# Three edits to a four-layer graph network kernel: barriers without POOL's drain, one gather group moved, one layer's normalisation moved from DVE to ACT

### What is the reference?

```python
def _layernorm(x, axis=-1, eps=1e-05):
    m = jnp.mean(x, axis=axis, keepdims=True)
    v = jnp.var(x, axis=axis, keepdims=True)
    return (x - m) / jnp.sqrt(v + eps)
...
    h = jnp.maximum(_layernorm(x, axis=-1), 0.0)
    x = x + _L0_gnn_ref(h, edge_attr_32, edge_index, ...)
    h = jnp.maximum(_layernorm(x, axis=-1), 0.0)
    x = x + _L1_gnn_ref(h, src, dst, edge_type_32, ...)
    h = jnp.maximum(_layernorm(x, axis=-1), 0.0)
    x = x + _L2_gnn_ref(h, src, dst, 50000)
    h = jnp.maximum(_layernorm(x, axis=-1), 0.0)
    x = x + _L3_gnn_ref(h, src, dst, 50000, ...)
```

### Which lines change?

- All six blocks pass `no_gpsimd_drain=True`: the barrier at the end of a block has no drain of POOL.
- `EARLY` goes from 37 to 36: the gathers of group 36 (8 indirect DMAs) are issued in `layer0` instead of `dense`.
- In layer 1, DVE's row sum, centring, sum of squares and scaling go. ACT now does, for each of the four tiles of a group, a Copy with `accum_out` (row sum) and a Square with `scale=8, bias=-sum/8` and `accum_out` (sum of squares), each waiting for the one before; then one Sqrt, and a Relu with a scale and a bias per partition, which writes both copies of the normalised rows at once. DVE keeps a reciprocal and gets a 128x4 product (`offset`). ACT's order becomes statistics, types, scaling, and its loop is unrolled over the 49 groups.

```diff
-EARLY = 37
+EARLY = 36
 LATE_TILES = (EG - EARLY) * TG
...
-        with nc.Block() as block:
+        with nc.Block(no_gpsimd_drain=True) as block:
...
         types = sb("l1_types", [P, 2, WIDE, GS])
-        cen = sb("l1_cen", [P, TG, D])
         h1 = sb("l1_h1", [P, 2, TG, 2, D])
-        squares = sb("l1_squares", [P, TG, D])
-        stats = k.bank[7][:, 0:TG]
-        roots = sb("l1_roots", [P, TG])
-        inverse = k.bank[7][:, TG:2 * TG]
+        unused = sb("l1_unused", [P, 2, D])
+        shift = sb("l1_shift", [P, 2, TG])
+        sums = sb("l1_sums", [P, 2, TG])
+        roots = sb("l1_roots", [P, 2, TG])
+        inverse = sb("l1_inverse", [P, 2, TG])
+        offset = sb("l1_offset", [P, 2, TG])
         z = sb("l1_z", [P, 2, WIDE, GS])
         agg = sb("l1_agg", [P, 2, GS])
         part = k.bank[6][:, 0:TG * D].rearrange("p (t d) -> p t d", d=D)
...
-        ln, sq_done, rooted, inverted = sem("l1_ln"), sem("l1_sq_done"), sem("l1_rooted"), sem("l1_inverted")
-        turned, doubled = sem("l1_turned"), sem("l1_doubled")
+        summed, shifted, squared, rooted, inverted = (
+            sem("l1_" + n) for n in ("summed", "shifted", "squared", "rooted", "inverted"))
+        turned, doubled, eps_made = sem("l1_turned"), sem("l1_doubled"), sem("l1_eps_made")
+        eps = sb("l1_eps", [P, 1])
...
+                vec.memset(eps[:, :], LN_EPS).then_inc(eps_made, 1)
...
 
                     now, done = r.within(EG), (r - 3).within(EG)
                     g = r
-                    n = g.n * 4
-                    if now:
-                        vec.wait_ge(gathered[g.buf], (g.half + 1) * (TG * 16))
-                        vec.tensor_reduce(stats[:, :], xs(g), AX.X, ALU.add).then_inc(ln, 1)
                     mask(r - 1, 0)
-                    if now:
-                        vec.wait_ge(ln, n + 1)
-                        vec.scalar_tensor_tensor(out=cen[:, :, :], in0=xs(r), scalar=float(D),
-                                                 in1=stats[:, :].unsqueeze(2).to_broadcast([P, TG, D]),
-                                                 op0=ALU.mult, op1=ALU.subtract).then_inc(ln, 1)
                     mask(r - 1, 1)
                     if now:
-                        vec.wait_ge(sq_done, g.n + 1)
-                        vec.tensor_reduce(roots[:, :], squares[:, :, :], AX.X, ALU.add).then_inc(ln, 1)
+                        vec.wait_ge(rooted, g.n + 1)
+                        vec.reciprocal(inverse[:, g.buf, :], roots[:, g.buf, :]).then_inc(inverted, 1)
+                        vec.wait_ge(inverted, g.n * 2 + 1)
+                        vec.scalar_tensor_tensor(out=offset[:, g.buf, :], in0=shift[:, g.buf, :], scalar=0.125, in1=inverse[:, g.buf, :],
+                                                 op0=ALU.mult, op1=ALU.mult).then_inc(inverted, 1)
                     g = r - 2
                     if g.within(EG):
                         vec.wait_ge(z_used, (g.n + 1) * PAIRS)
@@ -1361,44 +1360,52 @@
                                           k.inv_deg1[:, bass.ds(g.n * TG, TG)].unsqueeze(2).to_broadcast([P, TG, D]),
                                           ALU.mult).then_inc(updated, 1)
                     mask(r - 1, 2)
-                    if now:
-                        vec.wait_ge(rooted, r.n + 1)
-                        vec.reciprocal(inverse[:, :], roots[:, :]).then_inc(inverted, 1)
                     if done:
                         vec.wait_ge(updated, m + 1)
                         own = k.x_dst[:, bass.ds(g.n * TG, TG), :]
                         vec.tensor_tensor(own, part[:, :, :], own, ALU.add).then_inc(updated, 1)
-                    if now:
-                        vec.wait_ge(inverted, r.n + 1)
-                        if r.from_second():
-                            vec.wait_ge(turned, (r - 2).n + 1)
-                        scale_rows(vec, ln, cen[:, :, :], inverse[:, :], h1[:, r.buf, :, 0, :])
                     mask(r - 1, 3)
 
                 rounds(vec, EG, 3, step)
 
             @block.scalar
             def _(act):
-                def step(r):
-                    g = r
-                    if g.within(EG):
-                        act.wait_ge(types_in[g.buf], (g.half + 1) * 16)
-                        if g.from_second():
-                            act.wait_ge(z_made, (g - 1).n * MASKS)
-                        for n in range(1, WIDE):
-                            act.activation(types[:, g.buf, n, :], types[:, g.buf, 0, :], ACT.Copy,
-                                           bias=float(-2 * n)).then_inc(types_shifted, 1)
-                    if g.within(EG):
-                        act.wait_ge(ln, g.n * 4 + 2)
-                        act.activation(squares[:, :, :], cen[:, :, :], ACT.Square, scale=0.125).then_inc(sq_done, 1)
-                    g = r
-                    if g.within(EG):
-                        act.wait_ge(ln, g.n * 4 + 3)
-                        act.activation(roots[:, :], roots[:, :], ACT.Sqrt, bias=k.eps_col[:, 0:1]).then_inc(rooted, 1)
-                        act.wait_ge(ln, g.n * 4 + 4)
-                        act.activation(h1[:, g.buf, :, 1, :], h1[:, g.buf, :, 0, :], ACT.Copy).then_inc(doubled, 1)
-
-                rounds(act, EG, 0, step)
+                act.wait_ge(eps_made, 1)
+
+                def step(g):
+                    rows = xs(g)
+                    act.wait_ge(gathered[g.buf], (g.half + 1) * (TG * 16))
+                    for t in range(TG):
+                        if g.from_first() or t:
+                            act.wait_ge(summed, g.n * TG + t)
+                        act.activation(unused[:, 0, :], rows[:, t, :], ACT.Copy, accum_out=sums[:, g.buf, t:t + 1]).then_inc(summed, 1)
+                    if g.from_second():
+                        act.wait_ge(inverted, (g - 2).n * 2 + 2)
+                    act.wait_ge(summed, (g.n + 1) * TG)
+                    act.activation(shift[:, g.buf, :], sums[:, g.buf, :], ACT.Copy, scale=-0.125).then_inc(shifted, 1)
+                    act.wait_ge(shifted, g.n + 1)
+                    for t in range(TG):
+                        if g.from_first() or t:
+                            act.wait_ge(squared, g.n * TG + t)
+                        act.activation(unused[:, 1, :], rows[:, t, :], ACT.Square, scale=8.0, bias=shift[:, g.buf, t:t + 1],
+                                       accum_out=roots[:, g.buf, t:t + 1]).then_inc(squared, 1)
+                    act.wait_ge(squared, (g.n + 1) * TG)
+                    act.activation(roots[:, g.buf, :], roots[:, g.buf, :], ACT.Sqrt, scale=1.0 / (D * D),
+                                   bias=eps[:, 0:1]).then_inc(rooted, 1)
+                    act.wait_ge(types_in[g.buf], (g.half + 1) * 16)
+                    if g.from_second():
+                        act.wait_ge(z_made, (g - 1).n * MASKS)
+                    for n in range(1, WIDE):
+                        act.activation(types[:, g.buf, n, :], types[:, g.buf, 0, :], ACT.Copy,
+                                       bias=float(-2 * n)).then_inc(types_shifted, 1)
+                    act.wait_ge(inverted, g.n * 2 + 2)
+                    if g.from_second():
+                        act.wait_ge(turned, (g - 2).n + 1)
+                    for t in range(TG):
+                        act.activation(h1[:, g.buf, t], rows[:, t, :].unsqueeze(1).to_broadcast([P, 2, D]), ACT.Relu,
+                                       scale=inverse[:, g.buf, t:t + 1], bias=offset[:, g.buf, t:t + 1]).then_inc(doubled, 1)
+
+                unrolled(EG, 0, step)
 
...
                     g = r
                     if g.within(EG):
-                        pe.wait_ge(doubled, g.n + 1)
+                        pe.wait_ge(doubled, (g.n + 1) * TG)
                         if g.from_second():
                             pe.wait_ge(z_made, (g - 1).n * MASKS)
                         pe.sem_inc(k.pe_wait, 1)
```

### What does the profiler show before the change?

One profiled execution on the slowest core, in us unless ns is written; L12 is line 12 of the kernel. 1 busy time (PEld: TensorE's weight loads), 2 busy tenths in 40 slices (PEclk: granted clock), 3 DMA queues, 4 the chain that ended last, 5 costly groups with the idle time before them and its releaser, 6 DMA issues. The chain is left out here.

```text
span 2898.5 us, 35201 instructions
## 1 busy us (share of the span) xinstructions
PE 1942.6 (67%) x8621; PEld 1177.3 (41%) x8621; DVE 2246.8 (78%) x4626; ACT 892.4 (31%) x1872; POOL 2009.8 (69%) x1778
## 2 busy tenths in 40 slices
PE   2788886999995777777774677777776344666200
PEld 1566654444442222222221577676675122333100
DVE  2899996888885999999996888888886799888300
ACT  0455453555553122121220333333333112222100
POOL 0777774777765566565554688888886777788787
PEclk9988887999997999999998555555555555555555
DMA  5344443222221111111110233433433664122222
GB/s 176 106 130 124 124 130 82 54 63 60 66 58 40 35 34 38 35 40 40 37 40 20 46 48 44 48 46 45 48 44 33 230 230 143 22 8 12 14 15 14
DMA packets 186554, 189.80 MB, mean 65 GB/s; under 512 B 115137, under 2 KB 125641, under 8 KB 186205
## 3 DMA queue, kind: packets, MB, share of 16 engines
q0 software_dynamic: 100352, 52.39, 15.2%
q1 hardware_dynamic: 86137, 136.78, 15.1%
HBM read 115.05 MB, written 83.20 MB: 68 GB/s over the span
## 5 line engine op out<-in xcount | busy, mean ns | idle before, releaser
L1417 PE MATMUL bank<-l_z,l_wrel 128*64 128x512 f32 x1568 | 395.2, 626 | 135.8 <-DVE l_z L1322 135.8
L1322 DVE SCALAR_TENSOR_TENSOR l_z<-l_types,relcol,bank 128x2048 f32<-128x2048 f32 x196 | 458.1, 2338 | 11.6 <-PE bank L1440 10.7
L1714 PE MATMUL bank<-l_v,l_equal 128*128 128x65 f32 x1568 | 346.0, 418 | 50.3 <-DVE l_equal L1580 26.6
L1552 POOL DMA_INDIRECT sum_table<-l_sums,l_add_ring x196 | 310.3, 1583 | 84.4 <-issue 58.2
L1714 PEld LDWEIGHTS bank<-l_v,l_equal 128*128 128x128 f32 x1568 | 338.2, 332 | 68.1 <-issue 68.1
L676 POOL DMA_INDIRECT out_dram<-slots,last_idx x196 | 306.3, 1563 | 66.4 <-issue 63.7
L676 POOL DMA_INDIRECT x_table<-slots,last_idx x196 | 194.8, 994 | 210.6 <-DVE slots L1370 161.9
L671 POOL DMA_INDIRECT slots<-in_x_dram,src_idx x196 | 206.8, 1055 | 156.2 <-issue 127.8
L676 POOL DMA_INDIRECT x_table<-l_x,last_idx x196 | 202.2, 1032 | 93.6 <-issue 55.2
L671 POOL DMA_INDIRECT slots<-sum_table,src_back x196 | 206.8, 1055 | 70.6 <-issue 53.9
L1417 PEld LDWEIGHTS bank<-l_z,l_wrel 128*64 128x64 f32 x1568 | 97.7, 139 | 358.5 <-DVE l_z L1322 234.0
(11 more groups left out here) (273 smaller groups left out, 4356.6 us busy)
## 6 DMA issues: line engine op xcount, KB each, us to landing
x_table<-res SPq DMA_DIRECT2D x96, 256.0 KB
sum_table<-l_zeros SPq DMA_DIRECT2D x49, 292.5 KB
l_types<-type_row SPq DMA_DIRECT2D x49, 256.0 KB, 3.4
l_key_row<-src_row SPq DMA_DIRECT2D x49, 256.0 KB, 3.9
l_node_sums<-sum_table SPq DMA_DIRECT2D x16, 780.0 KB, 6.4
rows<-in_x_dram SPq DMA_DIRECT2D x48, 256.0 KB
l_outs<-x_table SPq DMA_DIRECT2D x16, 768.0 KB, 8.2
out_dram<-l_outs SPq DMA_DIRECT2D x16, 768.0 KB, 4.0
```

The source lines that it names most:

```text
L1322: vec.scalar_tensor_tensor(out=z[:, n % 2], in0=types[:, g.buf], scalar=k.relcol[:, n * WIDE:n * WIDE + 1], in1=k.bank[g.buf][:, :].unsque ...
L1417: pe.matmul(k.bank[3 + g.buf][at:at + D, :], wrel[:, n, :], z[:, n // WIDE % 2, n % WIDE, :], start=n < 2, stop=n >= PAIRS - 2).then_inc(z ...
L1552: pool.indirect_dma_start(k.sum_table[:, :], bass.IndirectOffsetOnAxis(ap=add_ring[:, g.buf, t:t + 1], axis=0), sums[:, g.buf, t, :], None ...
L1714: mm = pe.matmul(k.bank[5 * g.buf][:, t * (D + 1):(t + 1) * (D + 1)], equal[:, u, t * P:(t + 1) * P], v[:, u, :], start=u == 0, stop=u == ...
```

### What were the times without the change?

| what | value |
|---|---|
| median of 3 runs | 2894.01 us (2891.28 to 2904.08) |
| profiled execution: its own time / its span | 2900.17 us / 2898.5 us |
| PE, DVE busy | 1942.6 us (67%), 2246.8 us (78%) |
| ACT, POOL busy | 892.4 us (31%), 2009.8 us (69%) |
| granted TensorE clock, mean | 0.736 |
| steady stretch of layer 1, 1300 to 1450 us: DVE / PE / POOL / ACT busy | 143.25 / 113.70 / 90.37 / 31.49 us of 150 |
| an indirect gather of POOL in layer 1 | 965 ns, and 0.30 us of issue between two |
| steady stretch of layer 0, 590 to 620 us: DVE / PE / POOL / ACT busy | 24.33 / 28.54 / 22.90 / 15.92 us of 30 |

### What was expected?

The prediction took DVE to bound layer 1, busy 143 of 150 us there. From 2894 us it took 64 us for DVE's work, added 4 for layer 1's start and took 10 for drains: 2824 us, range 2796 to 2858.

### What happened to the run time?

The edit saved 2.8% of the run time.

The kernel after takes 2814.95 us (median of 4 runs, 2813.39 to 2817.45), beside 2895.51 us for the kernel before on the same chips: a ratio of 0.9719, 95% interval 0.9705 to 0.9733, or 80.6 us less.

The account below looks back on a forecast made before the run.

Parts of the forecast that it names:

- DVE's work out of layer 1's rounds: Layer 1: removing four DVE passes and a wait, adding one small product, takes rounds from 12.81 to 11.5 us, 64 us less.
- PE as the next limit: Layer 1 rounds: PE needs 9.5 us at full clock; DVE may wait 0.1 us for the transposes.
- the forecast's own sum of 11.45 us: Layer 1: the round left after removing DVE's passes and wait and adding the product with its wait; 11.5 us taken.
- ACT stays hidden: Layer 1: accumulating passes cost 0.5 us each, ACT's round 8.5 us; its chain has about 9 us and should stay hidden.
- The way to slower: Layer 1: accumulating passes over 1.1 us each push ACT's round past 13 us, about 2910 us; slower by over 0.5%: chance 0.03.
- layer 1's start: At layer 1's start ACT's chain is bare, costing 4 us once.
- The moved group: Group moved out of dense gains nothing: POOL already idles 28.4 us at dense's end, and PE binds layer 0.
- The mis-sized term: the drain: At block barriers: the drain is part of POOL's gaps; leaving it out saves 2 us at each of five, 10 us.

### Why was the prediction right, and which terms were off?

The forecast was 2824 us, 70 us less than before, with a range of 2796 to 2858; 2814.95 us were measured, 80.6 us less.

- **The main cause: DVE's work out of layer 1's rounds.** The forecast said that DVE binds layer 1 and that four passes and a wait out of each round bring it from 12.81 to 11.5 us, 64 us in all. The stretch from the first to the last of DVE's masks, its four large passes in each round, went from 625.1 to 565.1 us: 60 us. With this edit alone, the drains and the gathers left as before, the kernel took 2837.27 us, 57.0 us less, and the same 565.1 us for the masks. So the mechanism held. That its size came so close is in part luck, as the 60 us have two parts. The rounds without a fall of TensorE's clock went from 12.74 us on average to 11.63: 53 us over 48 rounds, 11 less than forecast. The other 7 us came from the clock, which the forecast did not have at all: ten rounds before were 0.7 us longer than the others, since the clock fell in them, and after the change none was. With three small products of PE added per round and nothing else changed, eight of the ten falls went, and the kernel before took 2892.02 us beside 2898.76.
- **PE as the next limit.** The forecast had 0.1 us of waiting for the transposes in each round; it is 0.20 us in every round. With it the forecast's own sum of 11.45 us gives 11.65, where 11.60 and 11.66 were measured. This wait, a round before that was taken as 12.81 us and is 12.74 on average, and 48 rounds instead of 49 make up the 11 us.
- **ACT stays hidden.** Forecast: 0.5 us for an accumulating pass and 8.5 us for ACT's round, in a chain with about 9 us of room. Measured: 0.38 us (sums) and 0.48 us (squares) from start to start, of which 0.19 us is the read of the accumulator, and 7.1 us for the round. The roots are ready 5.6 us before DVE asks for them. The way to slower, over 1.1 us for each pass, was far off. At layer 1's start, where the chain is bare, the first mask comes 14.9 us behind the first gather and not 11.6: 3.3 us, forecast as 4.
- **The moved group.** Issuing one group's gathers a stage later was forecast as worth nothing; alone it gave 2892.95 us beside 2894.24, which is no difference clear of noise (ratio 0.9988 to 1.0008).
- **The mis-sized term: the drain.** The step was "2 us at each of five barriers, 10 us". With POOL's drain left out at all six barriers and nothing else changed the kernel took 2872.97 us beside 2894.24, 21.3 us less. It was on the path at four places: behind layers 0, 1 and 2 the gap to POOL's next work shrank by 7.6, 6.3 and 4.3 us, and the time from the last scatter to the end by 4.1 us. Behind `dense`, the stage ahead of layer 0, where POOL had been waiting 20 us for the others, it cost nothing that shows, nor behind the first stage, `prepare`, where POOL's first gather comes at 70.4 to 71.5 us in every trace. The forecast spread a small cost evenly, where the trace of before already had gaps of 9.8, 7.8 and 7.1 us behind the layers that POOL ends last, and 28.4 us behind dense, which it does not.

So the gain was 10.6 us larger than forecast (80.6 for 70): 11.3 us from the drain's term, 0.7 from layer 1's start, 7 from the clock, 11 us less from DVE's work, and 2.6 us that the runs do not place, within the 4 us to which the ratio's interval is known.

The Trainium skill, page "VectorE: DVE Perf Modes", section "Rules for kernel authors", says of chained DVE operations that their number is what to keep small, not their semaphores. The traces agree on the number: a pass of 256 elements costs 0.33 us from start to start in a full queue, and four of them and a wait taken out, for one small product, shortened the round by 1.1 us. No run here changes the semaphores alone.

### What carries over to other kernels?

Where one engine sets the pace and another idles, count the start-to-start time that you remove from the first, and check only that the second's chain ends before it is asked for: ACT did 201 us more work here, and only the 3.3 us at layer 1's start were lost. A drain at a barrier is paid where its engine is the last to finish, so look for it in the gaps behind such stages. Before you price a small pass by its length, look at what TensorE's idle time does to its granted clock: 0.42 us of DVE work per round cost 46 us, of which about 11 were left once PE had three more small products per round to do, whose results nobody reads.

### What did the runs show of the hardware?

- The granted clock of TensorE fell after idle time far shorter than a round. In the kernel with one pass more, PE was idle 1.08 us ahead of the third mask's products and 0.3 to 0.6 us ahead of others, and the clock then fell for 3.4 us in 20 of 48 rounds. Rounds of 11.60 us with the same 1.08 us idle had no fall, rounds of 11.85 us had them in runs of four to six with seven clean rounds between, and rounds of 12.8 us had single ones. With 0.83 us of that idle time filled, all falls went at 11.85 us, and eight of ten at 12.8 us. From 1150 to 1440 us PE was idle for no longer than 1.08 us at a time in any of the traces. Why some 0.2 us a round decides this, the runs do not say.
- The Trainium skill, page "TensorE: Matmul & The Clock Gate", section "Part 1: The HAM clock gate", says that the throttled clock is the default and activity releases it. The trace agrees: eight products took 1.94 us at the higher level and 3.61 us at the lower, and added products alone kept the clock up.
- POOL's drain at a barrier stood for 4.3 to 7.6 us on the path behind layers 0 to 2, though the kernel waits for POOL's own DMAs ahead of it.
- ACT's accumulating pass over 64 elements is two instructions: 0.25 us (Copy) or 0.35 us (Square), and 0.19 us for the read. A Relu with scale and bias that writes 128 elements comes every 0.4 us.
